# Second mixture-of-experts layer: routed experts computed for every token, or for their own tokens in row blocks

## Chip, cores and metric

The kernel runs on one core of a Trainium2 chip. The metric is the device time in microseconds of that one core. TensorE (PE) multiplies, VectorE (DVE), ScalarE (ACT) and GpSimd (POOL) do the elementwise work, and SyncE (SP) and POOL issue the DMAs. Everything is f32 at the interface.

## What is computed

`x` holds 4 x 256 = 1024 tokens of 256 features. Four sublayers are added to it one after the other, each on the layer norm of `x`: a small expert layer chosen by token id, a first mixture of experts (32 experts, 6 per token, plus a shared unit of 256 hidden features), an attention over `ctx`, and a second mixture of experts. The change is in the last one:

```python
x = hidden_states.reshape(-1, Dd)                       # 1024 x 256, layer norm of x
shared = silu(x @ shared_gate_w) * (x @ shared_up_w) @ shared_down_w
logits = x @ router_w                                   # 8 experts
top_val, top_idx = top_k(logits, 2)
probs = zeros_like(logits).at[arange(T)[:, None], top_idx].set(sigmoid(top_val))
xin = probs.T[:, :, None] * x[None]                     # 0 where not chosen
gate, up = split(einsum('etd,edf->etf', xin, gate_up_w), 2)
h = silu(gate) * up                                     # 128 hidden features per expert
combined = shared + einsum('eti,eid->etd', h, down_w).sum(axis=0)
```

Each of the 8 routed experts and the shared unit is a gated layer of 256 x 128, 256 x 128 and 128 x 256. A token that did not choose an expert gets 0 from it.

## The kernel before

A tile is 128 tokens, so there are `NT` = 8 tiles, and a half `h` is `TH` = 4 tiles or 512 columns. PSUM is `ps`, 8 banks of 512 f32.

**The order of work is written out by hand, one list of instructions per engine**, with semaphores between them. An engine works through its list in order, so an instruction that waits holds up everything behind it on that engine.

**The second mixture of experts, before, is dense.** Its 9 units (shared and 8 routed) are worked through in both halves. The activations and weights are split in a rounded part and a rest, and each product is three matmuls (`split_product`, L1452, matmuls L1454 to L1456) of 512 columns. `gate_up` (L1488 ff.) makes 12 of them per unit and half, `down` another 6. ACT rounds (`round_gate_up`, `round_down`, L567, L572), DVE takes the rests (`rest_gate_up` L907, `rest_down` L912), multiplies the gate by the token's probability (`times_prob` L932), by `up` (L939) and by the probability again (L944), POOL takes the rest of the activation (`split_act` L501). The probabilities reach the tiles by a store to DRAM and a load that spreads each row over all partitions (`store_c` L383, coefficient loads L451 and L377). The sums stay in PSUM, are turned (`turn_sums(4, ...)` L1470) and added to `x` (`add_pair` L876), and `x` is stored (L463).

**The first mixture of experts, before, is already sparse**, and that machinery is what the change reuses:

- *Routing and places.* From the logits, DVE selects the experts (`route_groups`, `route_experts`, ends L1067). PE counts tokens per expert (L1647) and ranks them (L1653 to L1677). DVE turns ranks into slots (`place`, L1072 to L1084), builds two one-hot tables, by column (L1148) and by row (L1150) and their product (L1153), PE multiplies them (`table_part`, L1696), and DVE reads off which row each slot comes from (`table_rows`, ends with `row_from` L1168). `fills`, `item_values`, `item_places` (L1091 to L1135) find for each item its expert and its row block.
- *Row blocks and items.* The 1024 x 6 rows are 48 blocks ("packs") of 128 rows sorted by expert. Since an expert's rows may start or end inside a block, there are 48 + 31 = 79 (block, expert) items. POOL gathers a block's rows by an indirect DMA (`gather`, L522) up to `NG` = 8 blocks ahead, and scatters finished blocks to DRAM (`scatter`, L529).
- *One item.* PE: `turn_rows` (L1722) transposes block i+2, `sparse_up` (L1739) does gate and up of item i+1, `turn_act` (L1747) transposes the activation of item i, `sparse_down` (L1753) does down of item i-1. ACT: copies L755 and L762, silu L769. DVE: `act_across` (L1278) of item i, `times_up_e` (L1285) of item i+1, `y_into_pack` (L1296) of item i-1, which adds the down product into the block's result `y_pack`. These are plain f32 matmuls, two instructions each.
- Registers with the places of expert, block and result are loaded 8 items at a time on PE, ACT and DVE (`load_w_at`, `load_x_at`, `load_y_at`).
- *End.* After the last scatter SP loads the rows back (`load_y`, L438), and PE and DVE form the weighed sum (L1786, L1343, L1347).

The dense shared unit of the first layer is `gate_up`, then `down_shared` (L1609) and `add_shared` (L1197). In the attention, DVE and ACT prepare the first two units of the second layer on the side (at `i == 3` on ACT and `i == 4` on DVE, L567, L572, L907, L912).

Of the kernel before, what the change touches and what calls it, by code (L numbers as in the profile page):

```python
# [1 line left out]

# [3 lines left out]
P = 128  # L6
# [17 lines left out]
def block_kernel(nc, x_in, tok_in, ctx_in, ctxT_in, mask_in, gate0_in, w0_in, wx_in, gate1_in, w1_in, out):  # L24
# [12 lines left out]
    SH = [U[0], U[1] - E[1]]  # L37
    NE, K0 = E[0], TOP_K0

# [5 lines left out]
    ROWS = P * NT * PITCH  # L45

    XR, NG = NE + 4, 8
    STEPS1 = 2 * TH + 4
# [8 lines left out]
    assert U[0] == 2 and U[1] % 2 == 1 and SH == [2, 1] and K0 <= PITCH  # L57
    assert T * K0 == PACKS * P and COLS <= P and PACKS <= COLS and NE == 32

    cT_dram = nc.dram_tensor("coef_dram", (P, NT * 32), F32, kind="Internal").ap()

    hn_dram = nc.dram_tensor("hn_dram", (T, D), F32, kind="Internal").ap()

    ye_dram = nc.dram_tensor("ye_dram", (ROWS, D), F32, kind="Internal").ap()

    with ExitStack() as stack:
# [35 lines left out]
        own_code = sb("own_code", [P, 1])  # L104
        pick_b = sb("pick_b", [P, NT, K0], BF16)
        tri = sb("tri", [P, P], BF16)
# [6 lines left out]
        top_i = sb("top_i", [P, NT, 8], U32)  # L113
        top_f = sb("top_f", [P, NT, 8])
# [44 lines left out]
        with ExitStack() as ranks:  # L159
# [21 lines left out]
            at_col = sb("at_col", [P, TH, PACKS, K0], BF16, of=ranks)  # L181
        act = sb("act", [P, 2, HW])
# [23 lines left out]
        with ExitStack() as dispatch:  # L206
            at_row = sb("at_row", [P, NT, P, K0], BF16, of=dispatch)
            col_code = sb("col_code", [P, NT, 2, PACKS, K0], BF16, of=dispatch)
        negsc = sb("negsc", [P, NT, M])
# [14 lines left out]
        with ExitStack() as behind:  # L224
            y_in = sb("y_in", [P, NT, K0, D], of=behind)

            ctx_sb = sb("ctx_sb", [P, NEX, FC, D], of=behind)
            ctxT_sb = sb("ctxT_sb", [P, NEX, C, M], of=behind)
            mask_f = sb("mask_f", [P, B, M], of=behind)
            mask_big = sb("mask_big", [P, B, M], of=behind)  # L230
            with ExitStack() as weighing:
                w_diag = sb("w_diag", [P, NT, K0 - KD, P], of=weighing)
            coef = sb("coef", [P, 2, 4, NT * 32], of=behind)
            gated = sb("gated", [P, 2, HW], of=behind)
            yD = sb("yD", [P, C, T], of=behind)
            probs = sb("probs", [P, NT, TOP_K1], of=behind)
            e_eq = sb("e_eq", [P, NT, E[1], TOP_K1], of=behind)
            e_w = sb("e_w", [P, NT, E[1], TOP_K1], of=behind)
            ctok = sb("ctok", [P, NT, 32], of=behind)
            ctrn = sb("ctrn", [P, NT, 32], of=behind)  # L240
# [8 lines left out]
        ident_zero, neghalf_ready, zeroed = sem("ident_zero"), sem("neghalf_ready"), sem("ctok_zeroed")  # L249
# [3 lines left out]
        y_evac = {k: sem(f"y_evac{k}") for k in (1, 4)}  # L253
        y_turned = {k: sem(f"y_turned{k}") for k in (1, 2, 4)}
# [12 lines left out]
        prod_done = {j: sem(f"prod_done{j}") for j in (0, 2)}  # L267
        act_done = [sem(f"act_done{j}") for j in range(3)]
        act_hi_done = {j: sem(f"act_hi_done{j}") for j in (0, 2)}
        act_lo_done = {j: sem(f"act_lo_done{j}") for j in (0, 2)}  # L270
        down_done = {j: sem(f"down_done{j}") for j in (0, 2)}
        y_first = {j: sem(f"y_first{j}") for j in (0, 2)}
        gated_done = sem("gated_done")
        w_loaded = [[sem(f"w_loaded{l}_{s}") for s in range(2)] for l in range(2)]
        c_loaded = [sem(f"c_loaded{s}") for s in range(2)]
        c_first = [sem(f"c_first{h}") for h in range(2)]
        wgu_hi = [sem(f"wgu_hi{l}") for l in range(2)]
        wgu_lo = [sem(f"wgu_lo{l}") for l in range(2)]
        wdn_hi = {1: sem("wdn_hi")}
        wdn_lo = {1: sem("wdn_lo")}  # L280
# [3 lines left out]
        probs_done, iota_done = sem("probs_done"), sem("iota_f_done")  # L284
        ctrn_done, c_stored = sem("ctrn_done"), sem("c_stored")

        hn_stored = [sem(f"hn_stored{h}") for h in range(2)]
# [43 lines left out]
        def pack_by(i):  # L331
            return min(i, PACKS - 1)
# [4 lines left out]
        UNIT_FIRST = [(0, 0), (0, 1), (1, 0), (1, 1)]  # L337
        HALF_FIRST = [(0, 0), (1, 0), (0, 1), (1, 1)]

        def last_groups(n_units):  # L340

            return [(2 * n_units - 4 + i, n_units - 2 + u, h) for i, (u, h) in enumerate(HALF_FIRST)]

# [3 lines left out]
        def _(sp):  # L347
# [10 lines left out]
            def load_w_again(l, n, s):  # L358

                sp.wait_ge(wgu_lo[l], n - 1)  # L360
                sp.wait_ge(wdn_lo[l], n - 1)
                load_w(l, n, s)

# [4 lines left out]
            def store_hn(h):  # L368
                sp.wait_ge(h_even, NP + 2 * h + 2)
                sp.wait_ge(h_odd, NP + 2 * h + 2)  # L370
                r = slice(TH * h, TH * h + TH)
                sp.dma_start(hn_dram.rearrange("(q t) d -> q t d", t=NT)[:, r, :], hn[:, r, :]).then_inc(hn_stored[h], 16)

            def load_c(n, s):
                sp.wait_ge(act_done[2], 2 * n - 2)
                rows = cT_dram.rearrange("(q e) x -> e q x", q=4)
                sp.dma_start(coef[:, s, :, :], rows[n - SH[1], :, :].partition_broadcast(P)).then_inc(c_loaded[s], 16)  # L377

            def store_c(h):

                part = slice(TH * 32 * h, TH * 32 * h + TH * 32)
                sp.wait_ge(ctrn_done, h + 1)
                sp.dma_start(cT_dram[:, part], ctrn[:, :, :].rearrange("p t j -> p (t j)")[:, part])\  # L383
                  .then_inc(c_stored, 16)
                sp.wait_ge(c_stored, 16 * h + 16)
# [16 lines left out]
            store_hn(0)  # L402
            store_hn(1)
# [39 lines left out]
            load_w(1, 1, 1)  # L443

            load_w_again(1, 2, 0)
            load_w_again(1, 3, 1)
            for h in range(2):
                store_c(h)
                part = slice(TH * 32 * h, TH * 32 * h + TH * 32)
                rows = cT_dram.rearrange("(q e) x -> e q x", q=4)  # L450
                sp.dma_start(coef[:, 1, :, part], rows[0, :, part].partition_broadcast(P)).then_inc(c_first[h], 16)  # L451
            load_c(2, 0)
            load_c(3, 1)
            with sp.Fori(2, U[1] // 2) as i:
                for s in range(2):
                    load_w_again(1, 2 * i + s, s)
                    load_c(2 * i + s, s)
            load_w_again(1, U[1] - 1, 0)
            load_c(U[1] - 1, 0)

            for p in range(NP):
# [5 lines left out]
        def _(pool):  # L467
# [50 lines left out]
            def gather(c):  # L518

                if c >= NG:  # L520
                    pool.wait_ge(xg_turned, c - NG + 1)
                pool.indirect_dma_start(out=xg[:, c % NG, :], out_offset=None, in_=hn_dram,  # L522
                                        in_offset=bass.IndirectOffsetOnAxis(ap=row_from[:, c:c + 1], axis=0))\
                    .then_inc(gathered[c % NG], 16)

            def scatter(c):

                pool.wait_ge(y_done, min(c + NE, ITEMS))
# [1389 lines left out]
```

## Time and profile before

| | us |
|---|---|
| device time, median of 3 runs | 387.14 (385.37 to 387.52) |
| device time of the profiled execution | 383.85 |
| its span, first to last instruction | 382.1 |
| PE busy | 336.5 (88%) |
| DVE busy | 247.0 (65%) |
| ACT busy | 177.7 (47%) |
| POOL busy | 163.6 (43%) |
| mean granted TensorE clock | 0.967 |

Times below are microseconds from the span's start. The profiled execution has 1.75 us around its span. In timeline rows the columns are start, duration, engine, line, operation, output and inputs, count, and in brackets the idle time before it and what ended it. A matmul's own duration is longer than the distance to the next one, since matmuls are pipelined.

### The profile page before, as it was taken

Reading aid. Unit: us, or ns where it says so; the run is one execution under the profiler, and the core shown is the slowest. Engines: PE = TensorE matmul, PEld = TensorE weight load, DVE = VectorE, ACT = ScalarE, POOL = GpSimd, SP = SyncE. Lnnn points to the kernel's source line nnn. Section 1 sums busy time; section 2 is a strip of 40 time slices with the busy share of each in tenths; the row PEclk is TensorE's granted clock in tenths of the full one; section 3 lists DMA queues with packets and bytes.
Section 4 is the critical chain, followed back from the end, with each engine's and each line's share of the span. In section 5 each row is a group of like instructions: output and inputs, shape, how many; then the busy total and the mean of one; then the engine's idle time right before and its main releaser. Section 6 shows DMA issues by size and latency. Waiting matters only on the chain.

```text
span 382.1 us, 6143 instructions
## 1 busy us (share of the span) xinstructions
PE 336.5 (88%) x1643; PEld 271.3 (71%) x1643; DVE 247.0 (65%) x702; ACT 177.7 (47%) x419; POOL 163.6 (43%) x191
## 2 busy tenths in 40 slices
PE   7898987899999999997899997098699969999795
PEld 6687766778687888885787775076577858888583
DVE  4899774878644655555487787178596635666272
ACT  3635555443065666664433333602467714444242
POOL 4346653200577555277776667112122213222241
PEclk9999999899799999999999999689899999999999
DMA  7997010199856222133322228692020135646503
GB/s 214 406 422 322 1 57 1 49 339 304 243 165 210 83 84 83 44 97 98 111 99 82 85 96 305 237 421 112 0 84 8 36 82 110 113 105 126 84 1 111
DMA packets 25904, 53.77 MB, mean 141 GB/s; under 512 B 2704, under 2 KB 18960, under 8 KB 24848
## 3 DMA queue, kind: packets, MB, share of 16 engines
q1 hardware_dynamic: 21264, 40.81, 34.1%
q0 software_dynamic: 4608, 12.59, 9.9%
q8 instruction: 14, 0.23, 0.3%
q14 instruction: 18, 0.15, 0.1%
HBM read 38.58 MB, written 8.52 MB: 123 GB/s over the span
## 4 chain that ended last, share of the span: by engine, by line
PE 47%; DVE 18%; DMA 15%; ACT 8%; POOL 6%; issue 6%; DVEq 0%; ACTq 0%; SPq 0%; POOLq 0%
PE ps L1739 17%; PE ps L1753 8%; DMA w_raw<-w_dram 6%; DMA coef<-coef_dram 4%; PE ps L1722 2%; PE ps L1454 2%; PE ps L1747 2%; PE ps L1456 2%; PE ps L1455 2%; DVE stats L887 2%; PE ps L1786 2%; PE ps L1696 2%; DMA y_in<-ye_dram 2%; PE ps L1609 2%; DVE prod L939 2%
## 5 line engine op out<-in xcount | busy, mean ns | idle before, releaser
L1739 PE MATMUL ps<-wx,xs 128*128 x316 | 81.9, 382 | 2.5 <-ACT xs L762 1.8
L501 POOL TENSOR_TENSOR act_lo<-act,act_hi 128x512 fp32r<-128x512 f32 x34 | 46.8, 1387 | 78.8 <-ACT act_hi L625 58.1
L522 POOL DMA_INDIRECT xg<-hn_dram,row_from x48 | 45.9, 956 | 48.5 <-DVE row_from L1168 26.4
L1739 PEld LDWEIGHTS ps<-wx,xs 128*128 128x128 f32 x316 | 56.1, 191 | 9.9 <-issue 4.3
L529 POOL DMA_INDIRECT ye_dram<-y_pack,row_to x48 | 47.4, 987 | 26.7 <-DVE y_pack L1296 17.4
L1753 PE MATMUL ps<-wx,actT_e 128*128 x158 | 48.1, 387 | 0.0
L1278 DVE COPY actT_e<-ps 128x128 f32<-128x128 f32 x79 | 22.9, 290 | 35.3 <-PE ps L1747 34.7
L1296 DVE SCALAR_TENSOR_TENSOR y_pack<-ps,in_item,y_pack 128x256 f32 x79 | 38.2, 483 | 9.7 <-issue 5.6
L1454 PE MATMUL ps<-hT_hi,w_hi 128*128 128x512 f32 x88 | 36.1, 410 | 5.9 <-DVE prod L939 3.0
L762 ACT ACTIVATE xs<-xgT 128x256 f32 x79 | 32.7, 413 | 10.6 <-issue 2.9
L769 ACT ACTIVATE sil_e<-ps 128x128 f32<-128x128 f32 x79 | 21.8, 275 | 28.7 <-PE ps L1739 28.6
L1456 PE MATMUL ps<-hT_hi,w_lo 128*128 128x512 f32 x88 | 34.9, 396 | 0.0
L1455 PE MATMUL ps<-hT_lo,w_hi 128*128 128x512 f32 x88 | 34.8, 396 | 0.0
L755 ACT ACTIVATE xgT<-ps 128x256 f32<-128x256 f32 x48 | 18.4, 383 | 35.0 <-PE ps L1722 34.6
L1753 PEld LDWEIGHTS ps<-wx,actT_e 128*128 128x128 f32 x158 | 23.8, 191 | 6.0 <-issue 0.3
L488 POOL TENSOR_SCALAR veps<-meanvar 128x2 f32<-128x2 f32 x16 | 3.8, 240 | 53.2 <-DVE meanvar L890 52.9
L939 DVE TENSOR_TENSOR prod<-sil,ps 128x512 f32<-128x512 f32 x32 | 21.4, 682 | 7.2 <-ACT sil L611 6.5
L1285 DVE TENSOR_TENSOR act_e<-sil_e,ps 128x128 f32<-128x128 f32 x79 | 22.1, 280 | 3.9 <-ACT sil_e L769 3.4
L1454 PEld LDWEIGHTS ps<-hT_hi,w_hi 128*128 128x128 f32 x88 | 17.0, 193 | 10.7 <-DVE prod L939 3.7
L1786 PE MATMUL ps<-y_in,w_diag 128*128 128x256 f32 x48 | 12.6, 421 | 12.3 <-DMA y_in<-ye_dram 12.3
L907 DVE TENSOR_TENSOR w_lo<-w_raw,w_hi 128x512 fp32r<-128x512 f32 x11 | 11.1, 1013 | 18.8 <-ACT w_hi L567 18.6
L1747 PE MATMUL ps<-ident,act_e 128*128 128x128 f32 x79 | 22.1, 279 | 0.6 <-DVE act_e L1285 0.5
(210 smaller groups left out, 677.2 us busy)
## 6 DMA issues: line engine op xcount, KB each, us to landing
wx<-wx_dram SPq DMA_DIRECT2D x8, 1536.0 KB, 14.3
y_in<-ye_dram SPq DMA_DIRECT2D x4, 1536.0 KB, 11.4
w_raw<-w_dram SPq DMA_DIRECT2D x11, 384.0 KB, 6.0
y_pack<-zeros SPq DMA_DIRECT2D x1, 3584.0 KB, 15.5
coef<-coef_dram SPq DMA_DIRECT2D x7, 512.0 KB, 8.8
y_pack<-zeros SPq DMA_DIRECT2D x1, 1536.0 KB, 8.2
x<-x_dram SPq DMA_DIRECT2D x4, 256.0 KB, 3.7
ctxT_a<-ctxT_dram SPq DMA_DIRECT2D x4, 256.0 KB, 7.1
```

What stands on the lines that cost most here:

```text
L501: pool.tensor_tensor(act_lo[:, s, h, :], act[:, b, :], act_hi[:, s, h, :].bitcast(F32), ALU.subtract).then_inc(act_lo_done[j], 1)
L522: pool.indirect_dma_start(out=xg[:, c % NG, :], out_offset=None, in_=hn_dram, in_offset=bass.IndirectOffsetOnAxis(ap=row_from[:, c:c + 1], ...
L529: pool.indirect_dma_start(out=ye_dram, out_offset=bass.IndirectOffsetOnAxis(ap=row_to[:, c:c + 1], axis=0), in_=y_pack[:, D * c:D * c + D] ...
L762: a.activation(xs[:, i % 2, :], xgT[:, bass.ds(at, D)], ACT.Copy).then_inc(xs_done, 1)
L939: v.tensor_tensor(prod[:, b, :], sil[:, b, :], up, ALU.mult).then_inc(prod_done[j], 1)
L1296: v.scalar_tensor_tensor(y_pack[:, bass.ds(at, D)], ps[:, 6 + i % 2, 0:D], in_item[:, i:i + 1], y_pack[:, bass.ds(at, D)], ALU.mult, ALU.a ...
L1454: pe.matmul(dst, w_h, m_h, start=start, stop=False)
L1455: pe.matmul(dst, w_h, m_l, start=False, stop=False)
L1456: return pe.matmul(dst, w_l, m_h, start=False, stop=stop)
L1739: mm = pe.matmul(ps[:, 2 + i % 2, 0:2 * P], xs[:, i % 2, P * c:P * c + P], wx[:, bass.ds(w_at[i] + 2 * P * c, 2 * P)], start=(c == 0), sto ...
L1747: pe.transpose(ps[:, 4 + i % 2, 0:P], act_e[:, i % 2, :], ident[:, :]).then_inc(act_e_turned, 1)
L1753: pe.matmul(ps[:, 6 + i % 2, 0:D], actT_e[:, i % 2, :], wx[:, bass.ds(w_at[i] + GU, D)], start=True, stop=True).then_inc(dn_done, 1)
```

## The change

The 8 routed experts of the second layer now go through the item machinery: 1024 x 2 rows are 16 row blocks, and 16 + 7 = 23 items. All functions of the first layer's machinery take a record (`first_moe` or `second_moe`) with its sizes, tiles and offsets. The shared unit stays dense. Since the probability stands ahead of the gate and the up product here, each gathered block is multiplied by its rows' probabilities before it is turned (`weigh_rows`); the probabilities reach the rows through the tables, as three bf16 parts (`prob_parts`, `table1`, `table_rows1`). After the last scatter the two rows of each token are loaded and added to `x` (`add_rows`). The store of the layer norm to DRAM, the load of the 8 experts' weights (`wx1`, two loads of 4 experts) and the zeroing of `y_pack1` are new on SP; the loads of 8 units and of their coefficients, and the second unit's rounding during the attention, are gone. The number of matmul instructions for an item is the one of the first layer.

The diff, cut to its core:

```diff
@@ SP, after the loads of y_in
             load_w(1, 0, 0)
-            load_w(1, 1, 1)
-            ...
-            load_w_again(1, U[1] - 1, 0)
-            load_c(U[1] - 1, 0)
+            sp.wait_ge(y_sum, NP)
+            for e in range(0, NE1, 4):
+                part = slice(WC * e, WC * e + 4 * WC)
+                sp.dma_start(wx1[:, part], wx1_in[:, part]).then_inc(wx1_loaded, 16)
+            sp.wait_ge(x_new[2], NP)
+            sp.dma_start(y_pack1[:, :].rearrange("p (c d) -> p c d", d=D),
+                         zeros[:, :].unsqueeze(1).to_broadcast([P, PACKS1, D])).then_inc(y1_zeroed, 16)
+            store_hn(3, 0)
+            store_hn(3, 1)
+            sp.wait_ge(scattered, 16 * (PACKS + PACKS1))
+            for p in range(NP):
+                rows = ye1_dram.rearrange("(q t k) d -> q t k d", t=NT, k=K1)
+                sp.dma_start(y1_in[:, 2 * p:2 * p + 2, :, :], rows[:, 2 * p:2 * p + 2, :, :]).then_inc(y1_loaded[p], 16)
@@ POOL
-            for g, (n, h) in enumerate(UNIT_FIRST):
-                split_act(2, g, h, n, h, None)
-            ...
+            pool.wait_ge(rows_done, ROWS_DONE + 2)
+            packs_in_and_out(second_moe)
@@ ACT
                 if i == 3:
                     round_gate_up(1, 0, 0, False)
-                    round_down(1, 0, 0, False)
-                    round_gate_up(1, 0, 1, False)
-                    round_down(1, 0, 1, False)
...
+            logits_out(1)
             silu_gate(2, 0, 0, fresh=True)
+            silu_gate(2, 1, 0, fresh=True)
+            for n in range(len(TABLES1)):
+                ...
+            a.wait_ge(offs_done, 2 * OFFS)
+            rows_and_gates(second_moe)
@@ DVE
                 if i == 4:
                     rest_gate_up(1, 0, 0)
-                    rest_down(1, 0, 0)
-                    rest_gate_up(1, 1, 1)
-                    rest_down(1, 1, 1)
...
+            def weigh_rows(c):
+                n = PACKS + c
+                v.wait_ge(gathered[n % NG], 16 * (n // NG) + 16)
+                if c == 0:
+                    v.wait_ge(prob_sum, SUMS1 + 3)
+                v.tensor_scalar(xg[:, n % NG, :], xg[:, n % NG, :], prob_row[:, c:c + 1], None, ALU.mult)\
+                 .then_inc(xg_weighed, 1)
...
+            route1(0)
+            norm_even(3, 3)
+            prob_parts(0)
+            turned_lo(3, 1)
+            times_up_shared1(0)
+            route1(1)
+            v.wait_ge(count_done, 2)
+            v.tensor_copy(cnt_row1[:, :], ps[0:NE1, 3, 0:1].to_broadcast([NE1, P])).then_inc(cnt_done, 1)
+            prob_parts(1)
+            place(second_moe)
+            fills(second_moe)
...
+            table1(0)
+            table1(1)
+            item_values(second_moe)
+            times_up_shared1(1)
+            table_rows1()
+            item_places(second_moe)
+            for p in (0, 2, 1, 3):
+                add_shared(p, 1)
+            def weigh_first():
+                for c in range(3):
+                    weigh_rows(c)
+            def weigh_beside1(i):
+                if i + 3 < PACKS1:
+                    weigh_rows(i + 3)
+            items(second_moe, weigh_first, weigh_beside1)
+            v.wait_ge(x_shared, 2 * NP)
+            for p in range(NP):
+                add_rows(p)
@@ DVE, items(g, ahead, beside), the same order for both layers
+                ahead()
+                times_up_e(g.item0)
+                for i in range(g.ITEMS):
+                    act_across(g.item0 + i)
+                    if i + 1 < g.ITEMS:
+                        times_up_e(g.item0 + i + 1)
+                    if i >= 1:
+                        if (i - 1) % LOADS == 0:
+                            load_y_at(i - 1)
+                        y_into_pack(g, i - 1, y_at[i - 1])
+                    beside(i)
@@ PE
+            def turn_rows(g, c):
+                n = g.pack0 + c
+                if g.item0:
+                    pe.wait_ge(xg_weighed, c + 1)
+                else:
+                    pe.wait_ge(gathered[n % NG], 16 * (n // NG) + 16)
...
+                for i in range(g.ITEMS):
+                    if i + 2 < g.PACKS:
+                        turn_rows(g, i + 2)
+                    if i + 1 < g.ITEMS:
+                        ...
+                        sparse_up(g, i + 1, w_at[i + 1])
+                    ...
+                    turn_act(g.item0 + i)
+                    ...
+                    if i >= 1:
+                        sparse_down(g, i - 1, w_at[i - 1])
...
+            count(second_moe, range(TH))
+            ranks_of(second_moe, 0)
+            pe.wait_ge(sil_done[2], 1)
+            pe.wait_ge(act_done[2], 1)
+            gate_up(1, 1, 0, 0, 1, between=place_half)
+            down_shared(1, 0, range(TH))
+            items_begin(second_moe)
+            pe.wait_ge(slot_step, SLOTS + 1)
+            table_part1(0)
+            table_part1(1)
+            items_across(second_moe)
+            down_shared(1, 1, range(TH))
+            ...
+            items(second_moe)
```

`prob_parts(h)` is four maxima and eight small elementwise operations per half. `table1(n)` builds in bf16, for four tiles, one 128 x 1024 row table, one 128 x 128 column table and five products of the latter (one of them on ACT). POOL issues 8 gathers at first, then at item i the gather of block i+8 and, from item 7 on, the scatter of block i-7.

## Rows read from the trace of the kernel before

**Rows 1.** The page: its head, and the chain that ended last by engine.
```profile
span 382.1 us, 6143 instructions
...
PE 47%; DVE 18%; DMA 15%; ACT 8%; POOL 6%; issue 6%; DVEq 0%; ACTq 0%; SPq 0%; POOLq 0%
```
**Rows 2.** Timeline: last logits on PE, last additions on DVE.
```profile
295.62 1.90 PE L1575 MATMUL ps<-gate,hT 128*128 128x8 f32 x16
...
378.08 1.28 DVE L876 TENSOR_TENSOR x<-x,ps 128x512 f32<-128x512 f32 x2 [1.90 <-PE ps L1470]
```
**Rows 3.** Busy time: stretch, length, PE, PEld, DVE, ACT, POOL, then clock, DMA share, GB/s.
```profile
288.00:376.00 88.00, 81.04 (x375) 65.88 (x374) 50.47 (x112) 40.16 (x70) 24.88 (x23) 1.00 0.37 72
```
**Rows 4.** The chain that ended last, in order of time, in the attention.
```profile
278.53 0.33 DVE w_lo L912
...
279.46 0.34 DVE w_lo L912
```
**Rows 5.** Timeline: table load ahead of the second layer's first silu; first layer's first two gathers.
```profile
297.77 1.28 ACT L611 ACT_TABLE_LOAD   x1
...
98.27 1.23 POOL L522 DMA_INDIRECT xg<-hn_dram,row_from  x1 [26.42 <-DVE row_from L1168]
99.80 0.95 POOL L522 DMA_INDIRECT xg<-hn_dram,row_from  x1 [0.31 <-issue]
```
**Rows 6.** Five stages of the first layer, last logits to first item (columns as rows 3).
```profile
78.56:82.95 4.39, 4.33 (x28) 3.36 (x28) 3.37 (x30) 2.47 (x4) 0.00 (x0) 1.00 0.95 348
82.95:86.38 3.43, 3.27 (x22) 2.48 (x23) 2.73 (x15) 0.24 (x1) 0.00 (x0) 1.00 0.94 367
86.38:93.18 6.80, 6.38 (x41) 5.24 (x40) 6.73 (x12) 3.17 (x4) 0.00 (x0) 1.00 1.02 307
93.18:97.35 4.17, 4.17 (x26) 3.30 (x25) 2.10 (x14) 0.00 (x0) 0.00 (x0) 0.64 1.03 285
97.35:105.31 7.96, 7.09 (x25) 5.47 (x25) 4.95 (x15) 0.93 (x3) 5.51 (x6) 0.76 0.82 231
```
**Rows 7.** The 48 gathers: from issue to landing.
```profile
DMA to landing us min/median/max: 2.7/2.8/6.0
```
**Rows 8.** Timeline of one item of the first layer with row turning, and the next one's start.
```profile
128.34 0.38 PE L1722 MATMUL ps<-ident,xg 128*128 128x128 f32 x2
...
128.64 0.48 DVE L1296 SCALAR_TENSOR_TENSOR y_pack<-ps,in_item,y_pack 128x256 f32 x1
...
129.54 0.60 PE L1753 MATMUL ps<-wx,actT_e 128*128 x2
...
129.97 0.38 PE L1722 MATMUL ps<-ident,xg 128*128 128x128 f32 x2
```
**Rows 9.** Line L895: DVE scales 128x256 f32, SBUF to SBUF; ns min/median/max.
```profile
L895 DVE TENSOR_SCALAR hn<-x,meanvar,rstd x16: 380/412/414, 5.9 to 292.8; 128x256 f32<-128x256 f32 x16
```
**Rows 10.** First layer's item loops 2 to 44 (row turning), and 45 to 76.
```profile
109.27:184.15 74.88, 71.14 (x388) 58.86 (x386) 42.43 (x132) 43.87 (x129) 46.55 (x50) 1.00 0.35 107
184.15:233.45 49.30, 47.94 (x226) 38.48 (x227) 36.85 (x122) 19.40 (x65) 32.73 (x34) 1.00 0.33 114
```
**Rows 11.** The chain behind the first layer's last item: scatter and reload.
```profile
236.88 0.49 DVE y_pack L1296
...
239.34 2.42 DMA ye_dram<-y_pack,row_to
```
**Rows 12.** The four loads of y_in, 1536 KB each: from issue to landing.
```profile
DMA to landing us min/median/max: 6.5/11.4/16.4
```
**Rows 13.** Busy time and granted clock of four short stretches (columns as rows 3).
```profile
250.00:252.00 2.00, 2.00 (x7) 1.62 (x7) 0.82 (x3) 0.00 (x0) 0.00 (x0) 0.65 1.04 433
...
257.00:262.00 5.00, 3.90 (x21) 2.83 (x20) 4.06 (x12) 1.34 (x4) 1.38 (x3) 1.00 0.73 290
266.00:271.50 5.50, 1.80 (x11) 1.01 (x9) 4.69 (x16) 0.86 (x2) 1.39 (x3) 1.00 0.00 0
...
272.00:274.00 2.00, 2.00 (x7) 1.54 (x6) 0.00 (x0) 1.91 (x7) 0.00 (x0) 0.50 0.00 0
```

More of the change, by code:

```diff
@@ L21, with block_kernel @@
 WHOLE = 1.5 * 2.0 ** 23
-def block_kernel(nc, x_in, tok_in, ctx_in, ctxT_in, mask_in, gate0_in, w0_in, wx_in, gate1_in, w1_in, out):
+@dataclass
+class Experts:
+    NE: int
+    K: int
+    PACKS: int
+    ITEMS: int
+    COLS: int
+    XR: int
+    pack0: int
+    item0: int
+    slot0: int
+    place0: int
+    sel: Any
+    key: Any
+    slot_a: Any
+    slot_d: Any
+    slot_m: Any
+    cnt_row: Any
+    fill_a: Any
+    fill: Any
+    items_row: Any
+    begun: Any
+    of_item: Any
+    vals: Any
+    spread: Any
+    pack_a: Any
+    pack: Any
+    turned: Any
+    row_lo: Any
+    row_hi: Any
+    inside: Any
+    in_item: Any
+    off_w: Any
+    off_x: Any
+    off_y: Any
+    row_from: Any
+    row_to: Any
+    xgT: Any
+    y_pack: Any
+    wx: Any
+    rows: Any
+def block_kernel(nc, x_in, tok_in, ctx_in, ctxT_in, mask_in, gate0_in, w0_in, wx_in, gate1_in, w1_in, wx1_in, out):
     B, S, D = x_in.shape
@@ L232, in block_kernel @@
                 w_diag = sb("w_diag", [P, NT, K0 - KD, P], of=weighing)
[L233 to L240, printed above, removed]
+            wx1 = sb("wx1", [P, NE1 * WC], of=behind)
+        with ExitStack() as second:
+            y_pack1 = sb("y_pack1", [P, PACKS1 * D], of=second)
+            xgT1 = sb("xgT1", [P, PACKS1 * D], of=second)
+            y1_in = sb("y1_in", [P, NT, K1, D], of=second)
         wx = sb("wx", [P, NE * WC])
@@ new lines, in rows_and_gates, with load_x_at @@
+            def rows_and_gates(g):
+                x_at = {}
+                def load_x_at(i):
+                    many = slice(i, min(i + LOADS, g.ITEMS))
+                    _, got = nc.values_load_multi_w_load_instructions(
+                        g.off_x[0:1, many], engines=[mybir.EngineType.Activation], min_val=0, max_val=D * (g.XR - 1),
+                        skip_runtime_bounds_check_because="VectorE kept the pack below PACKS and took XR from it")
+                    x_at.update(zip(range(i, g.ITEMS), got))
+                load_x_at(0)
+                for i in range(2):
+                    rows_across(g, i)
+                    rows_of(g, i, x_at[i])
+                silu_e(g, 0)
+                for i in range(g.ITEMS):
+                    if i + 2 < g.PACKS:
+                        rows_across(g, i + 2)
+                    if i + 2 < g.ITEMS:
+                        if (i + 2) % LOADS == 0:
+                            load_x_at(i + 2)
+                        rows_of(g, i + 2, x_at[i + 2])
+                    if i + 1 < g.ITEMS:
+                        silu_e(g, i + 1)
@@ new lines, in items, with load_y_at @@
+            def items(g, ahead, beside):
+                y_at = {}
+                def load_y_at(i):
+                    many = slice(i, min(i + LOADS, g.ITEMS))
+                    _, got = nc.values_load_multi_w_load_instructions(
+                        g.off_y[0:1, many], engines=[mybir.EngineType.DVE], min_val=0, max_val=D * (g.PACKS - 1),
+                        skip_runtime_bounds_check_because="the pack was kept below PACKS")
+                    y_at.update(zip(range(i, g.ITEMS), got))
+                ahead()
+                times_up_e(g.item0)
+                for i in range(g.ITEMS):
+                    act_across(g.item0 + i)
[6 more added lines that the diff above has]
+                    beside(i)
+                y_into_pack(g, g.ITEMS - 1, y_at[g.ITEMS - 1])
```

960 lines of the change are left out of this document (440 added, 520 removed).

## Prediction

> **What bounds the kernel now.** I read the page's head and chain first, then the timeline of PE and DVE around the second layer, then the stages, item loops and tail of the first layer, since the change runs that machinery a second time. The span is 382.1 us, and PE holds 47% of the chain [rows 1]. The second layer's last logits are issued from 295.62 and end about 297.5; the last addition to `x` ends at 379.4 [rows 2], and the kernel ends 2.7 us later, after the last store. So the part that the change replaces is 297.5 to 382.1, 84.6 us. In it PE is busy 81.04 of 88.00 us [rows 3]: the 9 dense units are bound by PE. Removing 8 of them removes nearly all of it, and the question is what the sparse replacement costs as a chain, not as work.
>
> **The change part by part**, on the clock of this execution.
>
> *Attention.* DVE's rests for the second unit stand on the chain from 278.53 to 279.80, 1.27 us [rows 4]; they and their roundings on ACT go. PE's own work lets less through, so I take -1.0 us (bounds -1.3 and 0).
>
> *Dispatch, logits to first item.* The first layer took 26.75 us in five stages [rows 6]. Stage by stage:
> - Logits to selection, 4.39. The new selection has one round of maxima where the first layer had two, but stands behind the shared unit's product on DVE, which waits for the table load of 1.28 us [rows 5] and the silu. I take 4.5.
> - Selection to slots, 3.43. `prob_parts` adds 12 short operations, at some 0.18 (the engine's mean in this row is 2.73/15) 2.2 us; 0.8 of it fills a wait for the ranks and 0.35 goes with the narrower key. I take 4.5.
> - Tables, 6.80, DVE busy 6.73. The row tables have a third of the columns (2 experts per token where there were 6), the column tables a ninth of them but are five on DVE where they were two. I take 3.3.
> - Item values and row numbers, 4.17, half of it a wait for PE's long product. I take 2.6, the shared unit's second product included.
> - Row numbers to first item, 7.96. POOL starts 0.9 us after them, issues gathers 1.5 and 1.25 us apart [rows 5], each lands 2.8 us after its issue [rows 7], and DVE starts the items only when three blocks have arrived and are weighed: 0.9 + 2.8 + 2.8 + 0.4 = 6.9. The additions of the shared unit, some 2.6 us of DVE, lie in its shadow. I take 6.8, since the first item needs one block only.
>
> Sum 21.7 (bounds 18, all overlaps perfect, and 26.75, as the first layer): the first up product is at 319.2. Loads of `wx1`, the zeroing and the two stores of the norm run between 264 and 297, when DMA is nearly idle, and cost nothing; their cover is 20 us long.
>
> *Items.* The step that decides the case. In the first layer one loop of PE with row turning is 1.63 us, 128.34 to 129.97; the add of item i-1 into its block starts 0.30 into the next loop, since it waits for the down product that is issued last [rows 8]. In the second layer PE's `turn_rows(i+3)`, the first thing in loop i+1, waits for `weigh_rows(i+3)`. DVE has this behind `y_into_pack(i-1)`, and that waits for the down product at the end of PE's loop i. So PE stands still for: 0.30 to the start of the add, 0.40 of its 0.48 [rows 8] until the next operation starts, 0.41 for the weighing (a scaled 128x256 tile [rows 9]), and some 0.14 for the semaphore and the refill of PE: 1.25 us in each loop that turns rows. Nothing is queued on PE ahead of that wait to fill it. Bounds: 0, if DVE could pass the add, which its order does not allow, and 1.6.
>
> First up product to loop 2: 3.96 us in the first layer (105.31 to 109.27), here 7.0, with the wait for `weigh_rows(3)`, the one above and the register load of 8 places that DVE makes in between. Loops 2 to 13: the first layer's 43 loops took 74.88 us, 1.74 each with the register loads [rows 10]; 12 x 1.74 + 11 x 1.25 = 34.6. Loops 14 to 20, 49.30/32 = 1.54 each [rows 10]: 10.8. Start of the last loop but one to the last add: 233.45 to 237.37 [rows 11], 3.9. Together 56.3 us for 23 items; the last add ends at 375.5.
>
> *Tail.* In the first layer the last scatter landed 4.4 us after the last add, with two scatters standing in POOL's queue [rows 11]; here about one: 3.2. Four loads of 512 KB: the first of 1536 KB landed after 6.5 us and the last after 16.4, itself issued 1.5 later [rows 12], so 3.8 us per 1536 KB and 2.7 fixed; a third of the size makes 4.0 for the first and 7.5 for the last (bounds 5.5 and 9). Two additions of 512 columns, 1.4, and store and end 2.7 as before. Sum 14.8: 390.3.
>
> *Clock.* PE has little to do between 298 and 319, and after such pauses it runs at 1.2 of 2.4 GHz: 0.50 in 272 to 274, and 0.65 in 250 to 252, after the wait for the reload [rows 13]. PE's 1.63 us would be 3.26 there; for one and a half loops that is +2.5 (bounds 0 and rival B).
>
> Total: 390.3 + 2.5 - 1.0 = 391.8 against 382.1, **+9.7 us**. The profiled execution took 383.85, 1.75 around its span, and stands 3.3 below the median of 387.14; I add the difference to the median: **396.8**. No change, within 0.5% (about what a measurement of this kernel can tell), is 1.9 us either way.
>
> **Rivals.**
>
> *A. Forecast*, 0.62. Own range 392 to 402: half of what the bounds of dispatch, clock and tail give downward (8.2) and those of dispatch, tail and the wait per loop (5 + 1.5 + 4) upward.
>
> *B. The clock stays down in the items*, 0.10. Each loop of the forecast has PE work for 1.63 us and then waits for 1.25. In 257 to 262, where PE had work with pauses, it kept 1.00; in 266 to 271.5 it mostly waited, 1.80 us of work in 5.50, and then went to 0.50 [rows 13]; the new loops are of a kind between. At 1.2 GHz a loop is 3.26 of work, and the add starts 0.6 into the next: 3.26 + 0.6 + 0.95 = 4.8 for 2.88, over 11 loops +21, less the 2.5 already counted: about 415. Against it: at that level PE's work fills more of the loop, so the clock should come back, and only part would be paid. The Trainium skill, "TensorE: Matmul & The Clock Gate", section "A second HAM failure mode: psum-queue depth-cycling", says that short pauses of PE between groups of matmuls, when frequent enough, make it swing between half and full clock. By that rule the time would be this rival's; the trace has no stretch of just this kind to settle it.
>
> *C. The weighing costs PE nothing*, 0.10, **faster**. Place: `turn_rows` of loops 2 to 13. Then 12 x 1.25 = 15 us fall away: 376.8, -5.3, so 381.8. It decides from a wait per loop of 15 - 9.7 = 5.3 us over 12, 0.44 us: below that the kernel gets faster. For it: DVE is busy only 42.43 of 74.88 us [rows 10], so it has room for 0.4 us per item. Against it: room is not order; the weighing cannot pass the add in DVE's list.
>
> *D. The dispatch is as long as in the first layer*, 0.10: 26.75 for 21.7 is +5, 402. For it: each stage is a chain of dependent short operations whose gaps do not shrink with the sizes. Against it: the longest stage is set by table columns.
>
> *E. Dispatch, clock and tail all near their lower bounds*, 0.08: 18 for 21.7, 0 for 2.5, 5.5 for 7.5: -8.2, so 388.6, no measurable change.
>
> That the change does not do what it says I give nothing: 23 items and 16 blocks are constants of the program.
>
> **How the numbers follow.** Faster is C, 0.10; same is E, 0.08; slower are A, B and D, 0.82. The time is A's. The range runs from E's 388.6, with 2 us of slack because E's bounds are estimates, to a case between D and B: 386 to 408. It leaves out C and most of B, just under 2 in 10.
>
> **What would show it.** In the changed profile: the first up product of the second layer some 20 to 22 us after its last logits; idle time of PE at the transposes of L1722's successor, released by the weighed block, 12 times and about 1.2 us each; loops of 2.9 us with row turning and 1.4 to 1.5 without; the last add 56 us after the first up product; 14 to 15 us from it to the end; a granted clock below 1 at the start of the items only. I am wrong if the item loops run at 1.63 to 1.75 with the weighing beside them (then C), if the granted clock in them is near 0.5 (B), or if the dispatch takes 26 us or more (D).

## The result: slower, and the profile after

The changed kernel takes 393.16 us (median of 4 runs, 391.8 to 394.45), the kernel before 386.25 beside it (4 runs, 383.46 to 387.52): 1.021 times as long, 95% interval 1.016 to 1.026. The profiled execution took 393.71 us with a span of 392.0; the span of before was 382.1 [rows 1].

I read the page first, its head and its chain by engine:
```profile
span 392.0 us, 6253 instructions
...
PE 55%; DVE 17%; POOL 8%; issue 7%; DMA 7%; ACT 5%; DVEq 1%; ACTq 0%; POOLq 0%; SPq 0%
...
L1760 PE MATMUL ps<-ident,xg 128*128 128x128 f32 x128 | 26.5, 291 | 17.7 <-DVE xg L1458 14.5
```
DMA's share of the chain is halved and POOL's has grown [rows 1]. The last row is the case in one line: ahead of the transposes PE stood idle for 17.7 us in both layers together, 14.5 of them ended by DVE's weighing, line 1458.

The timeline of PE has the places of the second layer: last logits, first up product, a loop with row turning (one pass, for one item), the last turning, the start of the first loop without.
```profile
293.76 1.90 PE L1593 MATMUL ps<-gate,hT 128*128 128x8 f32 x16
...
317.22 2.07 PE L1769 MATMUL ps<-wx,xs 128*128 x4
...
329.81 0.44 PE L1760 MATMUL ps<-ident,xg 128*128 128x128 f32 x2 [0.94 <-DVE xg L1458]
330.08 1.05 PE L1769 MATMUL ps<-wx,xs 128*128 x4
330.97 0.27 PE L1777 MATMUL ps<-ident,act_e 128*128 128x128 f32 x1
331.08 0.60 PE L1784 MATMUL ps<-wx,actT_e 128*128 x2
332.61 0.44 PE L1760 MATMUL ps<-ident,xg 128*128 128x128 f32 x2 [0.94 <-DVE xg L1458]
...
359.18 0.44 PE L1760 MATMUL ps<-ident,xg 128*128 128x128 f32 x2 [0.94 <-DVE xg L1458]
...
360.89 1.03 PE L1769 MATMUL ps<-wx,xs 128*128 x4
```
The loop is 332.61 - 329.81 = 2.80 us, where the first layer's was 1.63 [rows 8]. What fills the 0.94 is in DVE's timeline of the same loop:
```profile
331.28 0.29 DVE L1246 COPY actT_e<-ps 128x128 f32<-128x128 f32 x1 [1.53 <-PE ps L1777]
331.49 0.28 DVE L1253 TENSOR_TENSOR act_e<-sil_e,ps 128x128 f32<-128x128 f32 x1
331.81 0.48 DVE L1267 SCALAR_TENSOR_TENSOR y_pack<-ps,in_item,y_pack 128x256 f32 x1
332.21 0.34 DVE L1458 TENSOR_SCALAR xg<-xg,prob_row 128x256 f32<-128x256 f32 x1
```
PE's down product ends at 331.68 (331.08 + 0.60), the add starts 0.13 later, the weighing 0.40 after that, and PE goes on at 332.61, 0.40 after the weighing has started. DVE itself stood idle for 1.53 of the 2.80 us just before: it had the time to weigh, but not the place.

Busy time and granted clock by stretch (columns as in rows 3):
```profile
308.00:312.00 4.00, 2.94 (x17) 2.21 (x14) 3.83 (x28) 0.10 (x1) 0.03 (x1) 0.60 0.00 0
312.00:316.00 4.00, 2.92 (x8) 1.64 (x6) 3.32 (x10) 0.00 (x0) 3.09 (x4) 0.50 0.23 66
...
320.00:324.00 4.00, 3.11 (x10) 2.13 (x9) 0.80 (x3) 1.47 (x5) 3.09 (x4) 0.50 0.39 118
324.00:328.00 4.00, 2.98 (x12) 1.90 (x11) 1.30 (x4) 0.84 (x4) 2.51 (x4) 0.77 0.33 103
328.00:344.00 16.00, 10.46 (x50) 6.98 (x48) 6.90 (x23) 5.91 (x17) 3.50 (x4) 1.00 0.12 37
```
PE ran at 1.2 GHz for the first three items, and at 2.4 in all later ones, though it stood still for a third of every loop with row turning.

The end is read from the chain in order of time (start, us, what):
```profile
368.56 0.49 DVE y_pack L1267
...
369.32 0.97 POOL ye_dram L620
...
374.43 0.97 POOL ye_dram L620
...
376.97 2.41 DMA ye_dram<-y_pack,row_to
379.38 0.02 issue
379.40 0.32 SPq L550
...
380.24 6.41 DMA y_in<-ye_dram
...
386.68 0.70 DVE x L1471
387.40 0.69 DVE x L1473
```
From 369.32 the chain runs over POOL, not over PE: scatters start every 1.27 us without waiting. The last add of the items starts at 375.06 and ends at 375.54, the last scatter starts at 376.97.

### The profile page after: what moved, and what is told of

The parts are those of the page before. It is cut to its first block, busy times and chain, and to the rows that moved or that the text cites. A ratio compares the mean times of both kernels' runs of the same rounds, so it can differ in the third digit from the quotient of the medians.

```text
span 392.0 us, 6253 instructions
## 1 busy us (share of the span) xinstructions
PE 319.3 (81%) x1582; PEld 252.5 (64%) x1582; DVE 249.1 (64%) x804; ACT 166.8 (43%) x426; POOL 170.8 (44%) x205
## 4 chain that ended last, share of the span: by engine, by line
PE 55%; DVE 17%; POOL 8%; issue 7%; DMA 7%; ACT 5%; DVEq 1%; ACTq 0%; POOLq 0%; SPq 0%
PE ps L1769 20%; PE ps L1784 9%; PE ps L1760 4%; POOL ye_dram L620 4%; DMA y_in<-ye_dram 3%; PE ps L1777 3%; PE ps L1515 2%; PE ps L1517 2%; PE ps L1516 2%; PE ps L1830 2%; PE ps L1735 2%; POOL act_lo L591 2%; PE ps L1847 2%; PE ps L1630 1%; DVE stats L916 1%
## 5 line engine op out<-in xcount | busy, mean ns | idle before, releaser
L1769 PE MATMUL ps<-wx,xs 128*128 x408 | 108.8, 390 | 2.9 <-ACT xs L801 1.5
L613 POOL DMA_INDIRECT xg<-hn_dram,row_from x64 | 61.2, 956 | 78.0 <-DVE row_from L1134 25.9
L620 POOL DMA_INDIRECT ye_dram<-y_pack,row_to x64 | 62.6, 978 | 52.1 <-DVE y_pack L1267 41.0
L1769 PEld LDWEIGHTS ps<-wx,xs 128*128 128x128 f32 x408 | 73.8, 194 | 13.0 <-issue 5.4
L1784 PE MATMUL ps<-wx,actT_e 128*128 x204 | 62.4, 389 | 0.0
L1760 PE MATMUL ps<-ident,xg 128*128 128x128 f32 x128 | 26.5, 291 | 17.7 <-DVE xg L1458 14.5
L1760 PEld LDWEIGHTS ps<-ident,xg 128*128 128x128 f32 x128 | 16.7, 145 | 30.9 <-DVE xg L1458 21.4
L591 POOL TENSOR_TENSOR act_lo<-act,act_hi 128x512 fp32r<-128x512 f32 x16 | 23.6, 1485 | 20.8 <-ACT act_hi L724 20.8
L1777 PEld LDWEIGHTS ps<-ident,act_e 128*128 128x128 f32 x102 | 14.5, 142 | 6.9 <-DVE act_e L1253 4.3
L694 ACT ACTIVATE sil<-ps 128x512 f32<-128x512 f32 x22 | 13.0, 589 | 13.4 <-PE ps L1517 13.4
```

Source lines behind the costliest of these rows:

```text
L591: pool.tensor_tensor(act_lo[:, s, h, :], act[:, b, :], act_hi[:, s, h, :].bitcast(F32), ALU.subtract).then_inc(act_lo_done[j], 1)
L613: pool.indirect_dma_start(out=xg[:, n % NG, :], out_offset=None, in_=hn_dram, in_offset=bass.IndirectOffsetOnAxis(ap=g.row_from[:, c:c + 1 ...
L620: pool.indirect_dma_start(out=g.rows, out_offset=bass.IndirectOffsetOnAxis(ap=g.row_to[:, c:c + 1], axis=0), in_=g.y_pack[:, D * c:D * c + ...
L1760: mm = pe.transpose(ps[:, n % 2, P * k:P * k + P], xg[:, n % NG, P * k:P * k + P], ident[:, :])
L1769: mm = pe.matmul(ps[:, 2 + n % 2, 0:2 * P], xs[:, n % 2, P * c:P * c + P], g.wx[:, bass.ds(at + 2 * P * c, 2 * P)], start=(c == 0), stop=( ...
L1777: pe.transpose(ps[:, 4 + n % 2, 0:P], act_e[:, n % 2, :], ident[:, :]).then_inc(act_e_turned, 1)
```

## The experiments

In the profiled executions the last logits start anywhere between 292.15 and 297.94 us, mostly because the first layer's dispatch (from its own last logits to its first up product) took between 28.3 and 32.1 us; no edit here touches that part. So I compare times from the start of the last logits on, and medians beside them. For the changed kernel: first up product after 23.46 us, end of the last add after 81.78, end of the kernel after 98.24.

**The weighing ahead of the add.** In VectorE's `items`, for the second layer:
```diff
+                    if g.item0:
+                        beside(i)
                     if i >= 1:
...
                         y_into_pack(g, i - 1, y_at[i - 1])
-                    beside(i)
+                    if not g.item0:
+                        beside(i)
```


> The weighing of block i+3 stands ahead of the add of item i-1 instead of behind it. Theory (VectorE's order holds TensorE): the transposes still wait for the weighing, which now starts when the product silu x up of the next item is done, 0.40 us sooner than behind the add; the loop with row turning falls from 2.81 to about 2.4 us, some 12 x 0.40 = 5 us in all, span about 387. Rival (VectorE's or ScalarE's amount of work sets the loop, not the order): nothing changes, 392. Rival (the weighing itself costs nothing, the loop is held by something else in this layer): nothing changes either.

Measured: 385.27 us (10 runs), 1.001 times the kernel before (0.997 to 1.006): this reordering alone takes back the loss. PE's timeline:
```profile
324.38 0.44 PE L1763 MATMUL ps<-ident,xg 128*128 128x128 f32 x2 [0.41 <-DVE xg L1461]
...
326.66 0.44 PE L1763 MATMUL ps<-ident,xg 128*128 128x128 f32 x2 [0.41 <-DVE xg L1461]
```
The loop is 2.28, so 0.52 less where I expected 0.40; PE still waits, 0.41 us. Loops 2 to 13 took 27.75 us for 33.88, 6.1 less. Another 3.0 us came ahead of loop 2 (6.77 from the first up product, before 9.79), where the same waits are shorter and the clock returned sooner too; this run does not tell the two apart. The order holds PE; by either rival nothing would have moved.

**The weighing one block further ahead**, in its old place behind the add:
```diff
-                if i + 3 < PACKS1:
-                    weigh_rows(i + 3)
+                if i == 0:
+                    weigh_rows(3)
+                if i + 4 < PACKS1:
+                    weigh_rows(i + 4)
```


> The same weighings in the same number, but block i+4 where i+3 was, so each is done a whole loop before TensorE transposes it. Theory (order): the idle time ahead of the transposes, 0.94 us, and the refill behind it go, the loop is the first layer's 1.63 to 1.70 us, 12 x 1.1 = 13 to 14 us in all, span 378 to 379, so below the kernel before. Rival (amount of work on VectorE): at most 3 us. Rival (TensorE's clock stays at half when the loops have no pauses to come back, or the gathers come too late for one more block of lead): loops stay above 2 us, gain under 8.

Measured: 378.3 us, 0.981 times the kernel before (0.972 to 0.990), span 377.3. On PE and on DVE:
```profile
330.15 0.38 PE L1762 MATMUL ps<-ident,xg 128*128 128x128 f32 x2
...
331.78 0.38 PE L1762 MATMUL ps<-ident,xg 128*128 128x128 f32 x2
```
```profile
332.08 0.48 DVE L1267 SCALAR_TENSOR_TENSOR y_pack<-ps,in_item,y_pack 128x256 f32 x1
332.48 0.34 DVE L1458 TENSOR_SCALAR xg<-xg,prob_row 128x256 f32<-128x256 f32 x1
333.17 0.29 DVE L1246 COPY actT_e<-ps 128x128 f32<-128x128 f32 x1 [0.35 <-PE ps L1779]
```
The loop is the first layer's 1.63 us. Add and weighing stand one behind the other as before, but the weighing is now for the turning after the next one, and nothing waits. From the first up product to the last add it is 40.83 us for 58.32, 17.5 less: 12 loops of 1.17 are 14.0, and 3.7 came ahead of loop 2 (6.10 for 9.79). Not all of that is the clock's earlier return: between the two kernels below that keep the clock up, with the weighing in its old place and one block ahead, this stretch still shrinks from 6.54 to 5.02, so some 1.5 of the 3.7 is the order and about 2.2 the clock. The expected 13 to 14 had left out this stretch.

**No weighing at all.** 

> Leaves out the multiplication of the 16 gathered row blocks by their probabilities; the transposes wait for the gathers alone. Theory (order): this is the most that any place of the weighing can give back; loops 1.63 to 1.70, the first item 0.4 to 1 us sooner, since nothing is weighed ahead of it: span 377 to 378, within about 1 us of the kernel that weighs one block further ahead. Rival (amount of work): clearly, by 4 us or more, faster than that kernel.

Measured: 372.58 us (5 runs, 371.62 to 377.94), 0.967 (0.958 to 0.976), loops 1.63. From the last logits the last add ends after 62.37 us, with the weighing one block ahead after 63.97: 1.6 us apart, a little over the 1 us expected. In these traces the work of the 16 weighings costs at most that; its place cost over 14. The medians say something else: they are 5.7 us apart (372.58 and 378.3), which is what the rival, the amount of work, asked for. The profiled execution took 377.94, and its first layer's dispatch (32.1 us) was as long as that of the kernel it stands beside (32.0). The four shorter executions, 371.62 to 372.98, left no trace, so where the other 4 us of the medians lie stays open. In the loops they do not show: those are 1.63 us with the weighing and without.

**Two operations per weighing.**
```diff
+                v.tensor_scalar(xg[:, n % NG, :], xg[:, n % NG, :], 1.0, None, ALU.mult)\
+                 .then_inc(xg_once, 1)
+                v.wait_ge(xg_once, c + 1)
                 v.tensor_scalar(xg[:, n % NG, :], xg[:, n % NG, :], prob_row[:, c:c + 1], None, ALU.mult)\
```


> Each block is first multiplied by 1.0 and then, behind a wait on that, by its probability; the place is that of the changed kernel. Theory (order: TensorE stands still until the weighing is done): every microsecond more of weighing is a microsecond more per loop: 0.34 us and its wait, 0.40 to 0.45 us, in 13 loops and once ahead of the first item, 5.5 to 6.5 us, span about 398. Rival (the wait of 0.94 us has slack in it, or the loop is held by another engine): under 2 us.

Measured: 398.52 us (396.59 to 404.99), 1.035 (1.022 to 1.048), span 395.1.
```profile
330.60 0.44 PE L1764 MATMUL ps<-ident,xg 128*128 128x128 f32 x2 [1.26 <-DVE xg L1462]
...
333.74 0.44 PE L1764 MATMUL ps<-ident,xg 128*128 128x128 f32 x2 [1.26 <-DVE xg L1462]
```
```profile
333.01 0.28 DVE L1459 TENSOR_SCALAR xg<-xg 128x256 f32<-128x256 f32 x1
333.33 0.35 DVE L1462 TENSOR_SCALAR xg<-xg,prob_row 128x256 f32<-128x256 f32 x1
```
The loop is 3.14 us. The added operation takes 0.28 us and the weighing starts 0.32 after the start of it; that comes out again as 0.33 per loop, idle on PE. The wait has no slack. The sum was under the expectation, 3.8 us later than in the changed kernel at the last add. Loops 2 to 13 took 37.4 for 33.9, since the added operation with its wait costs 0.32 and not 0.40 to 0.45; ahead of loop 2 nothing was lost (9.82 for 9.79), where the third up product ran at full clock.

**The changed kernel once more.** 

> The changed kernel itself once more, on the same chip as the three that follow, so that they have a neighbour. All theories: 393 us, 1.02 times the kernel before, loops with row turning 2.81 us. Open: TensorE's clock came back only after the third up product of the second layer (about 325), while with other places of the weighing it came back during the second (about 321). If that hangs on the order of the weighing it is late here again; if it varies from one execution to the next it may be early.

Measured: 392.28 us, 1.020 (1.015 to 1.026), loops 2.80. The clock:
```profile
320.00:324.00 4.00, 3.09 (x10) 2.11 (x9) 0.81 (x3) 1.25 (x4) 2.95 (x4) 0.50 0.36 114
324.00:328.00 4.00, 2.96 (x13) 1.89 (x12) 1.32 (x4) 1.15 (x4) 2.64 (x3) 0.78 0.31 98
```
It comes back late again, as in the first profile. With the double weighing, whose pauses are longer, the third up product was at full clock already. So how the return hangs on the order of the work is left open; that it comes late twice in the changed order is what is shown.

**The clock kept up.** In TensorE's list, with nothing else changed (`keep_clock(n)` is n products of the identity into the PSUM bank of the shared unit's gate; the added wait lets ScalarE read that bank first):
```diff
+            pe.wait_ge(sil_done[2], 2)
+            keep_clock(5)
             table_part1(0)
+            keep_clock(3)
             table_part1(1)
             items_across(second_moe)
             down_shared(1, 1, range(TH))
+            keep_clock(13)
```


> 21 products of the identity with itself, whose result nobody reads, stand in TensorE's waits of the second layer's dispatch: 5 and 3 ahead of the two table products, 13 behind the shared unit's last down product. The weighing stays as in the changed kernel. Theory (the term for the clock: the first loops and the shared down product run at half clock only because TensorE had paused): up products of the first items take 1.03 to 1.13 instead of 1.9 to 2.1 us, the last add comes 3 to 5 us sooner, span 387 to 389. Rival (the half clock stands beside waits for VectorE and costs nothing): 392 as before. Rival (the dummies hold up the table products or the first transposes): later, up to 395.

Measured: 390.5 us (388.13 to 393.91), 1.019 (1.012 to 1.026), span 386.4.
```profile
308.00:312.00 4.00, 3.41 (x21) 3.07 (x22) 3.83 (x22) 0.00 (x0) 1.29 (x2) 1.00 0.00 0
312.00:316.00 4.00, 3.29 (x25) 2.62 (x24) 2.29 (x6) 1.19 (x3) 3.08 (x4) 1.00 0.36 99
316.00:320.00 4.00, 3.16 (x18) 2.40 (x17) 1.33 (x5) 2.46 (x7) 3.08 (x4) 1.00 0.36 114
320.00:324.00 4.00, 2.40 (x12) 1.45 (x11) 1.72 (x6) 1.36 (x5) 3.08 (x4) 1.00 0.38 111
```
The first up product takes 1.13 us for 2.07, and from the last logits the last add ends after 78.35 us for 81.78: 3.4 less. The first up product itself starts no sooner (23.24 for 23.46), since it waits for gathers. The medians are only 1.8 to 2.7 apart, with intervals that overlap; the size rests on the profiles.

**Both edits.** 

> The weighing one block further ahead and the 21 dummy products together. Theory: the two gains are in different stretches and add up; the weighing alone made 378.3 us median, the clock another 2 to 3 us here (its cold loops were fewer): 375 to 376. Rival (the clock costs nothing once the loops run without pauses): 378.

Measured: 376.39 us, 0.979 (0.974 to 0.984), span 374.8. From the last logits the last add ends after 63.04 us, 0.9 less than with the weighing ahead alone, not 2 to 3: there the clock had cost less, and it was back during the second item. The gains do not add up in full. The medians are 1.9 us apart, with intervals that overlap.

**Twelve places per register load**, on top of both. 

> As the kernel with both, and the second layer's engines load 12 item places at a time into registers where they loaded 8: one reload inside its 23 items instead of two, at item 12, and none at item 16. Theory (VectorE's reload at item 16 delays an add by about 1 us, GpSimd's scatters pile up behind it at 1.27 us each and the last one starts 1.4 us after the last add): the last scatter starts 0.2 to 0.4 us after the last add, some 1.1 us are gained there and 0.5 to 1 us by the reload left out: 1.5 to 2 us below the kernel with both. Rival (the scatters are behind because each takes as long as an item): the 1.4 us stay, gain under 1 us.

Measured: 375.41 us, 0.974 (0.967 to 0.981). That is the fastest kernel here that computes everything, but the 1.0 us to the one before it is within their scatter, and from the last logits on it gained nothing: the last add ends after 63.72 us. The expected scatter at the last add did not come; the rival's lag stayed. DVE's last adds and POOL's last scatters:
```profile
356.99 0.48 DVE L1269 SCALAR_TENSOR_TENSOR y_pack<-ps,in_item,y_pack 128x256 f32 x1 [0.39 <-PE ps L1788]
357.67 0.48 DVE L1269 SCALAR_TENSOR_TENSOR y_pack<-ps,in_item,y_pack 128x256 f32 x1 [0.20 <-DVE y_pack L1269]
```
```profile
358.17 0.97 POOL L622 DMA_INDIRECT ye_dram<-y_pack,row_to  x1 [0.30 <-DVE y_pack L1269]
359.44 0.97 POOL L622 DMA_INDIRECT ye_dram<-y_pack,row_to  x1 [0.30 <-issue]
```
The last scatter still starts 1.77 us after the last add has started (1.91 in the changed kernel). The last two adds come 0.68 us apart, as PE has no up products between them any more, and POOL starts a scatter every 1.27. My theory of the reload explained the queue in the changed kernel, but not its end.

**The weights left out of the dispatch too.** 

> Leaves out the probabilities altogether: the short operations that take them apart, their three of the five column tables (so narrower table products too), their three row vectors and, as in the kernel without weighing, the multiplication of the row blocks. Beside that kernel (first up product 23.1 us after the last logits started) it shows what the weights cost in the dispatch. Theory (the prediction's terms: 12 short operations a half, 2.2 us for the half on the chain less 0.8 that fills a wait, three column tables in each of two parts, two more operations ahead of the row numbers): 2.5 to 3.5 us sooner, first up product 19.6 to 20.6 us after the last logits started. Rival (the chain there is TensorE's, the shared unit's products, and VectorE's weights lie in its shadow): under 1 us.

Measured: 373.11 us (4 runs, 370.79 to 375.34), 0.975 (0.969 to 0.982), span 369.0. The first up product starts 20.64 us after the last logits, in the kernel without weighing after 23.12: 2.5 us for the weights, the lower end of the expectation. The items then took 1.1 us longer, one more of them at half clock, and the two medians show no gain (373.11 and 372.58, each with its own neighbour).

**TensorE's up product ahead of the transposes.**
```diff
-                    if i + 2 < g.PACKS:
+                    if i + 2 < g.PACKS and not g.item0:
                         turn_rows(g, i + 2)
...
                         sparse_up(g, i + 1, w_at[i + 1])
+                    if i + 2 < g.PACKS and g.item0:
+                        turn_rows(g, i + 2)
```


> VectorE's order stays as in the changed kernel, but TensorE does the up product of item i+1 ahead of the transposes of block i+2 in each loop, so that the wait for the weighed block no longer holds the up product. Theory (two queues in order: what stands behind the waiting instruction is what pays): the up product's 0.88 us fills the idle 0.94 ahead of the transposes, which falls to 0.1 to 0.3; the product of the next loop then may wait for ScalarE's two copies, 0.38 + 0.42, of rows that come later. Loop 2.2 to 2.5 us, 4 to 7 us in all, about 386 to 389. Rival (only VectorE's own order counts, since add and weighing wait for the down product that is now later too): loop 2.8 us, 392.

Measured: 390.54 us, 1.018 (1.013 to 1.023).
```profile
332.02 1.12 PE L1769 MATMUL ps<-wx,xs 128*128 x4 [0.50 <-ACT xs L801]
333.08 0.44 PE L1760 MATMUL ps<-ident,xg 128*128 128x128 f32 x2
333.36 0.27 PE L1777 MATMUL ps<-ident,act_e 128*128 128x128 f32 x1
333.46 0.64 PE L1784 MATMUL ps<-wx,actT_e 128*128 x2
...
334.60 1.13 PE L1769 MATMUL ps<-wx,xs 128*128 x4 [0.50 <-ACT xs L801]
```
The 0.94 us ahead of the transposes are gone: the up product fills them. In their place stand 0.50 us ahead of the up product, for ScalarE's copies of rows that are turned later. The loop is 2.58 us, 0.22 better, and from the last logits the last add ends after 79.78 us for 81.78: 2.0 us, where 4 to 7 were expected. Most of the wait has moved to another engine.

## Why the prediction was right, and what of it was off

It said 396.8 us, 386 to 408, slower; measured were 393.16. By its own steps:

- **Attention**, -1.0. From the first addition of the reload to the last logits it was 47.26 us before, and 45.89 and 46.21 in the two profiles of the changed kernel, -1.05 to -1.4. But the nine other kernels have the same attention, and there it was 46.13 to 48.09, on both sides of the 47.26. So the traces allow -1.0 and do not show it.
- **Dispatch**, 21.7 us from the end of the logits: 317.22 less 295.66, 21.6. The parts erred both ways. Selection to slots took 5.7 for 4.5 (299.96 to 305.68), and the weights are not the reason. Without them VectorE waits in the place of `prob_parts`, and from its copy of the counts (`cnt_row`) to its first use of the ranks (`key`) it takes 0.90 us (300.13 to 301.03) where it took 2.29 (301.87 to 304.16): 1.4 on the chain, as counted. What was too small is the wait ahead of it, for PE's counts:
```profile
301.87 0.28 DVE L1483 COPY cnt_row<-ps 8x128 f32<-8x128 f32 x1 [1.91 <-PE ps L1668]
```
```profile
301.03 0.23 DVE L1032 SCALAR_TENSOR_TENSOR key<-ps,sel 128x64 f32<-128x64 f32 x1 [0.62 <-PE ps L1677]
```
The first line is the changed kernel's, the second that of the kernel without weights. The 1.91 us was 0.34 in the first layer. PE comes to the counts only behind the shared unit's six large products, and they ran at a granted clock of 0.50 (298.70 to 301.60) after it had stood still for 2.63 us. The other four stages took 0.2 to 0.6 less than their terms (4.3, 3.1, 2.3 and 6.2), 1.3 together, and made up for it. The kernel without weights puts the weights' whole price in the dispatch at 2.5 us.
- **Items.** The loop was 2.80 to 2.81 for 2.88, so the wait was 1.17 for 1.25: DVE's weighing took 0.34, not the 0.41 of a scaled tile [rows 9], and the other parts came as counted. That it is DVE's order and not its work is shown four times: one block further ahead the wait is gone, ahead of the add it shrinks, with a longer weighing it grows by just that, and without any weighing the loop is no shorter than with one block of lead.
- Loops 2 to 13: 33.9 for 34.6; 14 to 20: 10.7 for 10.8; the end 3.9. First up product to last add 58.3, where 56.3 and 2.5 for the clock were counted.
- **Clock**, +2.5. The dummies gave back 3.4, 3.3 of it ahead of loop 2 (6.54 for 9.79). PE ran at half clock for about three items, not one and a half.
- **Tail**, 14.8, measured 16.5. This term was too small. The last scatter landed 3.84 after the last add, for 3.2, since it stood in the queue. The rest is the reload: the loads took 7.25 us to the third landing, and behind it stood four additions of 0.69, not two; the fourth load was already there. (By its own figures, 2.7 fixed and a third of 3.8 for each load, the term for the loads was 7.8, not 7.5.)
- **From span to time.** The sum was 391.8 for a span of 392.0, +9.7 for +9.9. That it came so close is in part luck: the tail was 1.7 too small, against last logits 0.9 earlier than counted and items 0.5 shorter. Between the medians the change is +6.9. The 3.6 us between forecast and median come from a last step: I added 3.3 us because the profiled execution of before stood that far below its median. That of the changed kernel stood 0.5 above its own. What one profiled execution was off by did not carry over to the next kernel's.

The rivals: **B** did not come about. With a pause of 0.94 us in each loop of 2.80, the granted clock stayed at 1.00 from 328 to the end of the items. The Trainium skill, "TensorE: Matmul & The Clock Gate", section "A second HAM failure mode: psum-queue depth-cycling", says of one kernel that PE's short pauses between groups of matmuls came often enough to make it swing between the two levels. Here, with one pause in each loop, the trace shows no such swing. **C** is what one more block of lead makes of the kernel: 378.3 us median, 6.7 below the 385.02 of the kernel before beside it, where C gave -5.3; C as the prediction put it, with the changed kernel's own order, did not happen. **D** and **E** fell with the dispatch at 21.6.

So there was a gain in taking out the 8 dense units: with the weighing one block ahead the change makes the kernel about 2% faster (1 to 3). It was lost to the place of an operation of 0.34 us.

## What to carry to other kernels

Work that fits into an engine's idle time is free only if its place in that engine's list lets it run then. Ask of each added operation what it stands behind, and who waits for it in the same round; if that closes a circle through two engines in one loop, compute it one round earlier. Reordering the engine that waits helps less, since something else is then late, as the 0.50 us for ScalarE's copies were. And take differences between kernels from a point after the parts that vary by themselves.

## What I had not expected

- TensorE came back to full clock after about three items in the changed order, twice, and during the second with the weighing ahead of the add or one block further ahead (what decides it was not found); once back, it stayed, with a third of each loop with row turning idle.
- A second dependent operation on VectorE with a semaphore between them cost 0.33 us per loop: its own 0.28, and some 0.04 until the next one started.
- Scatters of 128 rows start 1.27 us apart on GpSimd (0.97 busy, 0.30 between), little below an item's 1.41 us. When VectorE stood still for 1.00 us at its register load, ahead of its add at 368.56, they piled up, and the queue shrinks by only 0.14 us per item.
